# Embedding lookups and a dot-interaction tower: table loads in 112 and 13 partitions, paired splits, two other work orders

## The chip, the cores and the metric

One core of a Trainium2 chip runs the whole kernel. The metric is the device time of one execution in microseconds: the median of three runs is 602.64 (601.25 to 604.51). Work is done by five engines with their own instruction streams: PE (matrix products and transposes), DVE and ACT (elementwise work), POOL (here: gathers, each issued as an indirect DMA) and SP (here: plain DMAs). They wait for each other through semaphores.

## The reference

For each of 2048 samples, 32 table rows of 256 numbers are looked up by id, all 496 dot products of pairs of rows are formed, 16 dense features are appended, and a tower of three layers follows:

```
e = stack([tbl_f[ids[:, f]] for f in range(32)], axis=1)     # 2048 x 32 x 256
z = dots of all pairs i < j of the 32 rows                   # 2048 x 496
h = concat([z, dense_ctx], axis=1)                           # 2048 x 512
h = relu(h @ W_top1 + b_top1)                                # 512
h = relu(h @ W_top2 + b_top2)                                # 256
y = h @ W_top3                                               # 1
```

The tables have 1000, 1250 or 12500 rows. All arithmetic is in float32.

## The kernel before

**Tiles.** The samples are worked off in 16 tiles of 128. A tile's work is a list of items, written out by hand in `schedule` (lines 31 to 45); PE, DVE and ACT walk through the same list in the same order. An item of period t is one of these:

- `c0` to `c7`: a unit of three or four gathered fields of tile t is turned (transposed, L349) on PE into a PSUM buffer. DVE copies its first half of 128 columns and ACT the second to `turned` (L486).
- `l0` to `l4`: a hot field of tile t is looked up without a gather: 48 bfloat16 products (L362) of a one-hot matrix with the table's three parts, which lie in SBUF. DVE and ACT copy the result in the same way (L486), then DVE makes the one-hot matrix of the next tile's same field (L494, 8 instructions).
- `d0` to `d7`: an eighth of the dots of tile t-1 (L380, 64 products each, 512 in all). After d7 DVE transposes the dots (L512, two instructions), copies the dense features and one part of the pairs (L265), and ACT copies the other part.
- `f`, `1.m`, `2.m`, `3`: the tower of tile t-2 (L392, L401, L415, L423).

Periods 0 and 1 have lists of their own, since there is nothing to dot or to feed to the tower yet; the last tile's dots and tower follow in a list without `c` and `l`.

**Hot fields.** Five of the 1000-row tables are kept in SBUF; tile 0 uses three of them as hot fields (29 fields are gathered), all other tiles five (27 are gathered). Each table is laid over 125 partitions of 8 rows. It comes in two half loads of 125 partitions by 4 rows (500 KB, L283), ten in all, into eight staging buffers, which are the space of `turned[1]`. Each half is split into three bfloat16 parts that add up to the float32 value: ACT casts (L571), DVE subtracts (L499), ACT casts the rest (L573), DVE subtracts again (L501). `split(0)` stands ahead of period 0; split n follows the n-th `c` item of tile 0, and the last ones follow c7. The first use of `turned[1]`, c0 of tile 1, waits until all ten are split.

**Gathers.** POOL issues one indirect DMA per gathered field (L331), 434 in all, into a ring of seven row buffers, each holding a unit. A unit's gathers wait until the unit seven places earlier has been turned by PE (semaphore `ring_ready`).

**PSUM ring.** Turned units and lookups share two PSUM buffers; PE waits on `ring_moved` until DVE and ACT have copied the item two places earlier.

**SP's queue.** The order of the DMAs is: the ids of tile 0, the table starts, half loads 0 and 1, the hot ids of tile 0 (broadcast to 125 partitions), half load 2, the ids of all other tiles, the hot ids of tile 1, half loads 3 to 9 (8 and 9 wait for a staging buffer), biases, dense features, and the weights. Then, for each tile, the hot ids of tile t+2 and the store of a finished row of results.

Of the kernel before, what the change touches and what calls it, by code (L numbers as in the profile page):

```python
# [8 lines left out]
I32 = mybir.dt.int32  # L9
# [7 lines left out]
LOADED = 8  # L17
# [13 lines left out]
def schedule(t, n_tiles):  # L31

    if t == 0:
        order = "c0 c1 c2 c3 c4 c5 l0 c6 l1 c7 l2"
    elif t == 1:
        order = "d0 d1 d2 d3 d4 d5 d6 d7 c0 l0 c1 l1 c2 c3 l2 c4 l3 c5 c6 l4 c7"
    elif t < n_tiles:  # L40
        order = ("c0 d0 f l0 c1 d1 1.0 1.1 d2 c2 l1 d3 c3 1.2 1.3 d4 c4 l2 d5 c5 2.0 2.1 d6 "
                 "c6 l3 d7 3 c7 l4")
    else:
        order = "d0 f d1 1.0 d2 1.1 d3 1.2 d4 1.3 d5 2.0 d6 2.1 d7 3"
    return [(x[0], int(x[1:].lstrip(".") or 0)) for x in order.split()]
# [58 lines left out]
def dlrm_tower(nc, dense, ids, starts, table, table_rows, fields, w1, b1, w2, b2, w3, out):  # L104
# [17 lines left out]
    LOADS = 2 * HOT  # L122
# [30 lines left out]
    with ExitStack() as ctx:  # L153
# [30 lines left out]
        loaded = [flat[:, u * VH * D:(u + 1) * VH * D].rearrange("p (v d) -> p v d", d=D) for u in range(LOADED)]  # L184
        parts = sb("parts", [VP, PARTS, HOT, VC, D], BF16)
        hot_ids = [sb(f"hot_ids{u}", [VP, HOT, P], I32) for u in range(2)]
# [54 lines left out]
        def table_of(j):  # L241


            first = sum(table_rows[:fields[j // 2]])
            rows_of = table[first:first + V, :].rearrange("(p c) d -> p c d", c=VC)
            return rows_of[:, j % 2 * VH:(j % 2 + 1) * VH, :]

        def part(k, j):


            return parts[:, k, j // 2, j % 2 * VH:(j % 2 + 1) * VH, :]

        def split_after(t, k):


            n = cold_no[t, k] + 1
            return [n] if n < UNITS else range(n, LOADS) if n == UNITS else []

# [15 lines left out]
        def _(sp):  # L274
            def load_hot_ids(t):
                sp.dma_start(hot_ids[t % 2][:].rearrange("p h s -> p (h s)"),  # L276
                             ids_hot[t:t + 1, :].to_broadcast([VP, HOT * P])).then_inc(hot_ids_landed[t % 2], 16)

            def load_table(j):
                if j >= LOADED:  # L280

                    sp.wait_ge(parts_made_dve, 2 * (j + 1 - LOADED))
                sp.dma_start(loaded[j % LOADED], table_of(j)).then_inc(table_landed[j % LOADED], 16)  # L283

            sp.dma_start(ids_all[:, 0:1, :], ids_cold[:, 0:1, :]).then_inc(ids_landed[0], 16)
            sp.dma_start(starts_sb[:], starts).then_inc(ids_landed[0], 16)
            load_table(0)
            load_table(1)
            load_hot_ids(0)
            load_table(2)  # L290
            sp.dma_start(ids_all[:, 1:, :], ids_cold[:, 1:, :]).then_inc(ids_landed[1], 16)  # L291
            load_hot_ids(1)
            for j in range(3, LOADS):
# [183 lines left out]
        def move_turned(eng, copy, c, t, kind, k):  # L477
            use, slots = use_no[t, kind, k], fields_of(t, kind, k)
            eng.wait_ge(ring_ready, DC * use + (1 + c))
            if use == uses_before(1):  # L480

                eng.wait_ge((parts_made_act, parts_made_dve)[c], 2 * LOADS)
# [7 lines left out]
        def _(dve):  # L490
            def make_one_hot(t, h, end):
                dve.wait_ge(hot_ids_landed[t % 2], 16 * (t // 2 + 1))
                for v in range(VC):
                    last = dve.tensor_scalar(one_hot[:, v, h:end, :], hot_ids[t % 2][:, h:end, :], row_no[:, v:v + 1], None, ALU.is_equal)  # L494
# [73 lines left out]
        def _(act):  # L568
            def split(j):
                act.wait_ge(table_landed[j % LOADED], 16 * (j // LOADED + 1))  # L570
                act.copy(part(0, j), loaded[j % LOADED]).then_inc(parts_made_act, 1)  # L571
                act.wait_ge(parts_made_dve, 2 * j + 1)
                act.copy(part(1, j), loaded[j % LOADED]).then_inc(parts_made_act, 1)  # L573
# [22 lines left out]
            for t in range(TILES + 1):  # L596
                for kind, k in schedule(t, TILES):
                    if kind in "cl":
                        move_turned(act, act.copy, 1, t, kind, k)
                    if kind == "c":  # L600
                        for j in split_after(t, k):
                            split(j)
# [57 lines left out]
```

## Time and profile before

| what | value |
|---|---|
| median of three runs | 602.64 us |
| profiled execution | 600.93 us |
| its span, first to last instruction | 598.7 us |
| PE busy with products | 538.8 us (90%) |
| POOL busy | 420.1 us (70%) |
| DVE busy | 283.8 us (47%) |
| ACT busy | 170.6 us (28%) |
| chain that ended last | PE 72%, DMA 11%, POOL 7%, issue 4% |
| mean granted TensorE clock | 0.977 |

Busy time leaves out register work, semaphores and the issuing of plain DMAs. An engine's idle time is put down to what ended it; "issue" means that the profile shows nothing that it waited for. Rows give times in microseconds from the start of the span.

### The profile page before, as it was taken

What the parts mean: (1) busy time and instruction counts of PE and PEld (TensorE: products, weight loads), DVE (VectorE), ACT (ScalarE), POOL (GpSimd) and SP (SyncE); (2) the same over time, 40 slices, a digit from 0 to 9 for tenths busy, and PEclk for the clock granted to TensorE, in tenths of its full rate; (3) what the DMA queues carried; (4) which work ended last, traced back from release to release, by engine and by line L of the source; (5) the groups of instructions that cost most, each with busy time, mean ns of one, the idle gap of its engine ahead of it and who ended that gap; (6) DMA issues with size and microseconds to landing.
All of it is one profiled execution on the core that took longest, in us unless ns stands there. A gap on an engine that the chain in (4) does not pass through costs nothing.

```text
span 598.7 us, 29606 instructions
## 1 busy us (share of the span) xinstructions
PE 538.8 (90%) x13701; PEld 505.5 (84%) x13701; DVE 283.8 (47%) x911; ACT 170.6 (28%) x355; POOL 420.1 (70%) x441
## 2 busy tenths in 40 slices
PE   0347378999999999999999999999999999999997
PEld 0236368999999999999999999998999899899986
DVE  1576617446454645546464546454464635353212
ACT  2444303222222222232322222222323223222312
POOL 6777727777777777777777777777777777777600
PEclk9997759999999999999999999999999999999999
DMA  5556723334343343434343434434343434333300
GB/s 145 192 198 198 247 64 104 109 108 130 107 125 109 113 124 108 130 109 130 107 129 107 127 108 115 123 109 130 109 130 109 130 108 124 111 106 107 100 4 2
DMA packets 27302, 71.03 MB, mean 119 GB/s; under 512 B 9638, under 2 KB 9786, under 8 KB 27052
## 3 DMA queue, kind: packets, MB, share of 16 engines
q0 software_dynamic: 20832, 56.91, 33.5%
q1 hardware_dynamic: 6348, 12.24, 5.7%
q8 instruction: 108, 1.77, 1.2%
q14 instruction: 14, 0.11, 0.1%
HBM read 69.11 MB, written 0.01 MB: 115 GB/s over the span
## 4 chain that ended last, share of the span: by engine, by line
PE 72%; DMA 11%; POOL 7%; issue 4%; SPq 2%; DVE 2%; ACT 1%; POOLq 0%
PE ring_ps L362 28%; PE dots_ps L380 15%; PE ring_ps L349 14%; PE feat_ps L401 9%; DMA turned<-in_table 8%; POOL rows L331 7%; PE hid_ps L415 3%; DMA rows<-in_table,ids_all 3%; PE feat_ps L392 1%; SPq L291 1%; DVE one_hot L494 1%; PE hid_ps L423 1%; SPq L283 1%; SPq L276 0%; PE ring_ps L440 0%
## 5 line engine op out<-in xcount | busy, mean ns | idle before, releaser
L331 POOL DMA_INDIRECT rows<-in_table,ids_all x434 | 419.3, 966 | 144.8 <-issue 120.9
L362 PE MATMUL ring_ps<-one_hot,parts 125*128 125x128 bf16 x3744 | 227.3, 222 | 8.9 <-DVE turned L486 8.9
L362 PEld LDWEIGHTS ring_ps<-one_hot,parts 125*128 125x128 bf16 x3744 | 220.7, 99 | 10.8 <-issue 7.5
L486 ACT COPY turned<-ring_ps 128x128 f32<-128x128 f32 (+2 forms) x206 | 108.1, 526 | 327.2 <-PE ring_ps L349 165.1
L486 DVE COPY turned<-ring_ps 128x128 f32<-128x128 f32 (+2 forms) x206 | 107.2, 527 | 186.0 <-PE ring_ps L349 117.5
L494 DVE TENSOR_SCALAR one_hot<-hot_ids,row_no 125x128 bf16<-125x128 int32 (+2 forms) x600 | 129.4, 304 | 60.8 <-PE ring_ps L362 59.8
L349 PE MATMUL ring_ps<-ident,rows 128*128 128x128 f32 x868 | 127.2, 289 | 31.8 <-DMA rows<-in_table,ids_all 31.7
L349 PEld LDWEIGHTS ring_ps<-ident,rows 128*128 128x128 f32 x868 | 98.1, 147 | 40.8 <-DMA rows<-in_table,ids_all 20.1
L380 PE MATMUL dots_ps<-turned 128*32 128x32 f32 x8192 | 108.7, 202 | 14.6 <-DVE turned L486 7.5
L380 PEld LDWEIGHTS dots_ps<-turned 128*32 128x32 f32 x8192 | 91.9, 113 | 33.4 <-issue 12.4
L401 PE MATMUL feat_ps<-feats,w_sb 128*128 128x128 f32 x480 | 60.7, 279 | 0.0
L401 PEld LDWEIGHTS feat_ps<-feats,w_sb 128*128 128x128 f32 x480 | 56.0, 192 | 0.8
L512 DVE STREAM_TRANSPOSE squares<-dots_ps 128x512 f32<-128x512 f32 x32 | 20.9, 690 | 29.9 <-PE dots_ps L380 29.9
L415 PE MATMUL hid_ps<-hid,w_sb 128*128 128x128 f32 x240 | 29.6, 276 | 0.5 <-ACT hid L588 0.5
L415 PEld LDWEIGHTS hid_ps<-hid,w_sb 128*128 128x128 f32 x240 | 28.0, 192 | 0.7 <-ACT hid L588 0.7
L588 ACT ACTIVATE hid<-feat_ps,b_sb 128x128 f32<-128x128 f32 x60 | 17.1, 368 | 25.3 <-PE feat_ps L401 25.3
L499 DVE TENSOR_TENSOR turned<-turned,parts 125x1024 f32<-125x1024 f32 x10 | 12.2, 1221 | 15.6 <-ACT parts L571 15.6
L501 DVE TENSOR_TENSOR parts<-turned,parts 125x1024 bf16<-125x1024 f32 x10 | 12.7, 1268 | 11.1 <-ACT parts L573 11.1
L571 ACT CAST parts<-turned 125x1024 bf16<-125x1024 f32 x10 | 10.4, 1045 | 21.9 <-DMA turned<-in_table 21.9
L593 ACT ACTIVATE hid<-hid_ps,ends_sb 128x128 f32<-128x128 f32 x30 | 9.4, 364 | 19.5 <-PE hid_ps L415 19.5
L573 ACT CAST parts<-turned 125x1024 bf16<-125x1024 f32 x10 | 10.4, 1045 | 13.5 <-DVE turned L499 13.5
L583 ACT COPY feats<-feat_ps 128x512 f32<-128x512 f32 x15 | 8.8, 585 | 11.1 <-PE feat_ps L392 11.1
(36 smaller groups left out, 69.9 us busy)
## 6 DMA issues: line engine op xcount, KB each, us to landing
rows<-in_table,ids_all POOLq DMA_INDIRECT x434
turned<-in_table SPq DMA_DIRECT2D x10, 500.0 KB
hot_ids<-in_ids SPq DMA_DIRECT2D x16, 312.5 KB
w_sb<-in_W_top SPq DMA_DIRECT2D x1, 1024.0 KB
w_sb<-in_W_top SPq DMA_DIRECT2D x1, 512.0 KB
out<-y_row SPq DMA_DIRECT2D x16, 0.5 KB
ids_all<-in_ids SPq DMA_DIRECT2D x1, 240.0 KB, 21.5
dense_sb<-in_dense_ctx SPq DMA_DIRECT2D x1, 128.0 KB, 18.7
```

Source lines behind the costliest of these rows:

```text
L331: pool.indirect_dma_start(rows[n % ROWS][:, a, :], None, table, bass.IndirectOffsetOnAxis(ap=ids_all[:, t, f:f + 1], axis=0),).then_inc(ro ...
L349: last = pe.transpose(ring_ps[use % RING][:, c, a, :], rows[n % ROWS][:, a, c * P:(c + 1) * P], ident[:])
L362: last = pe.matmul(ring_ps[use % RING][:, c, 0, :], parts[:, x, h, v, c * P:(c + 1) * P], one_hot[:, v, h, :], start=(v == 0 and x == 0), ...
L380: last = pe.matmul(dots_ps[q * SQ:(q + 1) * SQ, g, :], x, x, start=(c == 0), stop=(c == DC - 1))
L401: last = pe.matmul(hid1_ps[:, m, :], w1_sb[:, c, m * P:(m + 1) * P], feats[:, c, :], start=(c == 0), stop=(c == FC - 1))
L415: last = pe.matmul(hid2_ps[:, m, :], w2_sb[:, c, m * P:(m + 1) * P], hid1[:, c, :], start=(c == 0), stop=(c == C1 - 1))
L486: copy(turned[t % 2][:, c, :, slots[0]:slots[-1] + 1], ring_ps[use % RING][:, c, 0:len(slots), :].rearrange("p f s -> p s f")).then_inc(ri ...
L494: last = dve.tensor_scalar(one_hot[:, v, h:end, :], hot_ids[t % 2][:, h:end, :], row_no[:, v:v + 1], None, ALU.is_equal)
L499: dve.tensor_tensor(loaded[j % LOADED], loaded[j % LOADED], part(0, j), ALU.subtract).then_inc(parts_made_dve, 1)
L501: dve.tensor_tensor(part(2, j), loaded[j % LOADED], part(1, j), ALU.subtract).then_inc(parts_made_dve, 1)
L512: dve.transpose(squares[:, rows_j.start * N:rows_j.stop * N].rearrange("p (j i) -> p j i", i=N), dots_ps[:, :, rows_j].rearrange("p s j -> ...
L588: act.activation(hid1[:, m, :], hid1_ps[:, m, :], ACT.Relu, bias=b1_sb[:, m:m + 1]).then_inc(hid1_moved, 1)
```

## The change

Five things differ. (1) A table is one load over all of its 8 rows a partition, but in two DMAs, one of partitions 0 to 111 and one of partitions 112 to 124; there are four staging buffers of a whole table, and the fifth table waits for the first to be split. (2) The looked-up ids are broadcast to 128 partitions and read on 125. (3) A table is split in two halves that go side by side through the steps: both halves are cast, both subtracted, both cast, both subtracted. Table 0 is split ahead of period 0, tables 1 to 4 behind c0, c2, c4 and c5 of tile 0. (4) Period 1 mixes the dots with the turns and lookups, and period 0 has its lookups one item earlier. (5) The last tile has its lookups l2, l3 and l4 earlier, and c7 is its last item. On SP, the hot ids of tile 0 come behind table 0, and the ids of the other tiles behind table 1.

```diff
-LOADED = 8
+LOADED = 4
+SPLIT = 112
+
+SPLIT_AFTER = [("c", 0), ("c", 2), ("c", 4), ("c", 5)]
@@ schedule
     if t == 0:
-        order = "c0 c1 c2 c3 c4 c5 l0 c6 l1 c7 l2"
+        order = "c0 c1 c2 c3 c4 l0 c5 l1 c6 l2 c7"
     elif t == 1:
-        order = "d0 d1 d2 d3 d4 d5 d6 d7 c0 l0 c1 l1 c2 c3 l2 c4 l3 c5 c6 l4 c7"
+        order = "d0 c0 d1 l0 d2 c1 d3 l1 d4 c2 d5 c3 l2 d6 c4 l3 d7 c5 c6 l4 c7"
+    elif t == n_tiles - 1:
+        order = ("c0 d0 f l0 c1 d1 1.0 1.1 d2 c2 l1 d3 c3 1.2 1.3 d4 l2 c4 d5 l3 c5 2.0 2.1 d6 "
+                 "l4 c6 d7 3 c7")
     elif t < n_tiles:
         order = ("c0 d0 f l0 c1 d1 1.0 1.1 d2 c2 l1 d3 c3 1.2 1.3 d4 c4 l2 d5 c5 2.0 2.1 d6 "
                  "c6 l3 d7 3 c7 l4")
@@ buffers
-        loaded = [flat[:, u * VH * D:(u + 1) * VH * D].rearrange("p (v d) -> p v d", d=D) for u in range(LOADED)]
+        loaded = [flat[:, u * VC * D:(u + 1) * VC * D].rearrange("p (v d) -> p v d", d=D) for u in range(LOADED)]
-        hot_ids = [sb(f"hot_ids{u}", [VP, HOT, P], I32) for u in range(2)]
+        hot_ids = [sb(f"hot_ids{u}", [P, HOT, P], I32) for u in range(2)]
@@ sync engine
             def load_table(j):
                 if j >= LOADED:
-                    sp.wait_ge(parts_made_dve, 2 * (j + 1 - LOADED))
-                sp.dma_start(loaded[j % LOADED], table_of(j)).then_inc(table_landed[j % LOADED], 16)
+                    sp.wait_ge(parts_made_dve, 4 * (j + 1 - LOADED))
+                first = sum(table_rows[:fields[j]])
+                rows_of = table[first:first + V, :].rearrange("(p c) d -> p c d", c=VC)
+                for p in (slice(0, SPLIT), slice(SPLIT, VP)):
+                    sp.dma_start(loaded[j % LOADED][p], rows_of[p]).then_inc(table_landed[j % LOADED], 16)
...
             load_table(0)
+            load_hot_ids(0)
             load_table(1)
-            load_hot_ids(0)
-            load_table(2)
             sp.dma_start(ids_all[:, 1:, :], ids_cold[:, 1:, :]).then_inc(ids_landed[1], 16)
             load_hot_ids(1)
-            for j in range(3, LOADS):
+            for j in range(2, HOT):
                 load_table(j)
@@ vector engine
             def split(j):
-                dve.wait_ge(parts_made_act, 2 * j + 1)
-                dve.tensor_tensor(loaded[j % LOADED], loaded[j % LOADED], part(0, j), ALU.subtract).then_inc(parts_made_dve, 1)
-                dve.wait_ge(parts_made_act, 2 * j + 2)
-                dve.tensor_tensor(part(2, j), loaded[j % LOADED], part(1, j), ALU.subtract).then_inc(parts_made_dve, 1)
+                halves_of = halves(loaded[j % LOADED])
+                for u, x in enumerate(halves_of):
+                    dve.wait_ge(parts_made_act, 4 * j + 1 + u)
+                    dve.tensor_tensor(x, x, part(0, j)[u], ALU.subtract).then_inc(parts_made_dve, 1)
+                for u, x in enumerate(halves_of):
+                    dve.wait_ge(parts_made_act, 4 * j + 3 + u)
+                    dve.tensor_tensor(part(2, j)[u], x, part(1, j)[u], ALU.subtract).then_inc(parts_made_dve, 1)
...
-                    if kind == "c":
-                        for j in split_after(t, k):
-                            split(j)
+                    if t == 0 and (kind, k) in SPLIT_AFTER:
+                        split(SPLIT_AFTER.index((kind, k)) + 1)
@@ scalar engine
             def split(j):
-                act.wait_ge(table_landed[j % LOADED], 16 * (j // LOADED + 1))
-                act.copy(part(0, j), loaded[j % LOADED]).then_inc(parts_made_act, 1)
-                act.wait_ge(parts_made_dve, 2 * j + 1)
-                act.copy(part(1, j), loaded[j % LOADED]).then_inc(parts_made_act, 1)
+                act.wait_ge(table_landed[j % LOADED], 32 * (j // LOADED + 1))
+                halves_of = halves(loaded[j % LOADED])
+                for u, x in enumerate(halves_of):
+                    act.copy(part(0, j)[u], x).then_inc(parts_made_act, 1)
+                for u, x in enumerate(halves_of):
+                    act.wait_ge(parts_made_dve, 4 * j + 1 + u)
+                    act.copy(part(1, j)[u], x).then_inc(parts_made_act, 1)
```

`halves(x)` gives the first four and the last four rows of each partition.

## Rows read from the trace of the kernel before

**Rows 1.** Busy time, share of the span and instructions of each engine.

```profile
PE 538.8 (90%) x13701; PEld 505.5 (84%) x13701; DVE 283.8 (47%) x911; ACT 170.6 (28%) x355; POOL 420.1 (70%) x441
```

**Rows 2.** Groups by line: busy us, mean ns | idle us before them, what ended it.

```profile
L331 POOL DMA_INDIRECT rows<-in_table,ids_all x434 | 419.3, 966 | 144.8 <-issue 120.9 <-PE ring_ps L349 17.1 <-PE ring_ps L362 4.6
...
L380 PE MATMUL dots_ps<-turned 128*32 128x32 f32 x8192 | 108.7, 202 | 14.6 <-DVE turned L486 7.5 <-issue 7.0
...
L486 DVE COPY turned<-ring_ps 128x128 f32<-128x128 f32 (+2 forms) x206 | 107.2, 527 | 186.0 <-PE ring_ps L349 117.5 <-PE ring_ps L362 68.5
...
L499 DVE TENSOR_TENSOR turned<-turned,parts 125x1024 f32<-125x1024 f32 x10 | 12.2, 1221 | 15.6 <-ACT parts L571 15.6
```

**Rows 3.** POOL in order of time: start us, us, instruction [idle before <-releaser].

```profile
3.67 1.10 POOL L331 DMA_INDIRECT rows<-in_table,ids_all  x1 [2.11 <-DVE ids_all L533]
...
75.05 0.95 POOL L331 DMA_INDIRECT rows<-in_table,ids_all  x1 [0.30 <-issue]
86.76 0.94 POOL L331 DMA_INDIRECT rows<-in_table,ids_all  x1 [10.76 <-PE ring_ps L349]
...
564.68 0.94 POOL L331 DMA_INDIRECT rows<-in_table,ids_all  x1 [0.30 <-issue]
```

**Rows 4.** Chain that ended last, in order of time: start us, us, what.

```profile
115.33 1.98 PE feat_ps L401 x16
...
378.65 1.98 PE feat_ps L401 x16
...
400.31 4.69 DMA rows<-in_table,ids_all
```

**Rows 5.** Stretches: length, busy us (count) of each engine, granted clock, DMA share, GB/s.

```profile
70.30:84.60 14.30, 8.05 (x513) 7.54 (x514) 1.52 (x8) 0.00 (x0) 4.48 (x5) 0.50 0.48 135
84.60:108.00 23.40, 21.39 (x296) 20.71 (x297) 14.68 (x53) 6.43 (x13) 16.07 (x17) 0.94 0.31 89
```

**Rows 6.** Table loads to c0 of tile 1 in time; SP's queue to 75 us.

```profile
1.68 0.70 SPq L283 DMA_DIRECT2D turned<-in_table  x2
...
65.31 1.04 ACT L571 CAST parts<-turned 125x1024 bf16<-125x1024 f32 x1 [0.92 <-DMA turned<-in_table]
...
70.33 2.44 PE L380 MATMUL dots_ps<-turned 128*32 128x32 f32 x144 [7.05 <-DVE turned L486]
...
84.51 1.97 PE L349 MATMUL ring_ps<-ident,rows 128*128 128x128 f32 x8
...
q1 hardware_dynamic: 4633, 8.09, 30.0%
```

**Rows 7.** DVE's splits and one-hots beside POOL's gathers, in order of time.

```profile
17.92 1.22 DVE L499 TENSOR_TENSOR turned<-turned,parts 125x1024 f32<-125x1024 f32 x1 [1.79 <-ACT parts L571]
17.97 2.00 POOL L331 DMA_INDIRECT rows<-in_table,ids_all  x1 [0.30 <-issue]
...
20.26 1.27 DVE L501 TENSOR_TENSOR parts<-turned,parts 125x1024 bf16<-125x1024 f32 x1 [1.11 <-ACT parts L573]
20.27 0.95 POOL L331 DMA_INDIRECT rows<-in_table,ids_all  x1 [0.31 <-issue]
...
28.78 5.16 DVE L494 TENSOR_SCALAR one_hot<-hot_ids,row_no 125x384 bf16<-125x384 int32 x16
...
54.11 1.70 DVE L494 TENSOR_SCALAR one_hot<-hot_ids,row_no 125x128 bf16<-125x128 int32 x8
```

**Rows 8.** The end of the last gathered tile, in order of time.

```profile
557.11 0.87 PE L349 MATMUL ring_ps<-ident,rows 128*128 128x128 f32 x6 [0.28 <-DMA rows<-in_table,ids_all]
...
568.96 1.31 DVE L512 STREAM_TRANSPOSE squares<-dots_ps 128x512 f32<-128x512 f32 x2 [1.66 <-PE dots_ps L380]
...
569.95 2.85 PE L362 MATMUL ring_ps<-one_hot,parts 125*128 125x128 bf16 x48
...
570.74 0.54 DVE L486 COPY turned<-ring_ps 128x384 f32<-128x384 f32 x1
...
573.31 0.75 PE L380 MATMUL dots_ps<-turned 128*32 128x32 f32 x64 [0.51 <-issue]
```

More of the change, by code:

```diff
@@ L121, in dlrm_tower @@
     VH = VC // 2
-    LOADS = 2 * HOT
     DG = SQ // 8
@@ L239, in made_by, with halves @@
             return one_hots.index((t, h)) + 1
[L241 to L246, printed above, removed]
+        def halves(x):
+            return [x[:, u * VH:(u + 1) * VH, :] for u in range(2)]
         def part(k, j):
[L251 to L257, printed above, removed]
+            return halves(parts[:, k, j, :, :])
         def pick(copy, half):
@@ L276, in load_hot_ids @@
                 sp.dma_start(hot_ids[t % 2][:].rearrange("p h s -> p (h s)"),
-                             ids_hot[t:t + 1, :].to_broadcast([VP, HOT * P])).then_inc(hot_ids_landed[t % 2], 16)
+                             ids_hot[t:t + 1, :].to_broadcast([P, HOT * P])).then_inc(hot_ids_landed[t % 2], 16)
             def load_table(j):
                 if j >= LOADED:
-                    sp.wait_ge(parts_made_dve, 2 * (j + 1 - LOADED))
-                sp.dma_start(loaded[j % LOADED], table_of(j)).then_inc(table_landed[j % LOADED], 16)
+                    sp.wait_ge(parts_made_dve, 4 * (j + 1 - LOADED))
[3 more added lines that the diff above has]
+                    sp.dma_start(loaded[j % LOADED][p], rows_of[p]).then_inc(table_landed[j % LOADED], 16)
             sp.dma_start(ids_all[:, 0:1, :], ids_cold[:, 0:1, :]).then_inc(ids_landed[0], 16)
@@ L480, in move_turned @@
             if use == uses_before(1):
-                eng.wait_ge((parts_made_act, parts_made_dve)[c], 2 * LOADS)
+                eng.wait_ge((parts_made_act, parts_made_dve)[c], 4 * HOT)
             if t > 1 and use == uses_before(t):
@@ L493, in make_one_hot @@
                 for v in range(VC):
-                    last = dve.tensor_scalar(one_hot[:, v, h:end, :], hot_ids[t % 2][:, h:end, :], row_no[:, v:v + 1], None, ALU.is_equal)
+                    last = dve.tensor_scalar(one_hot[:, v, h:end, :], hot_ids[t % 2][0:VP, h:end, :], row_no[:, v:v + 1], None, ALU.is_equal)
                 last.then_inc(one_hot_made, end - h)
             def split(j):
-                dve.wait_ge(parts_made_act, 2 * j + 1)
-                dve.tensor_tensor(loaded[j % LOADED], loaded[j % LOADED], part(0, j), ALU.subtract).then_inc(parts_made_dve, 1)
-                dve.wait_ge(parts_made_act, 2 * j + 2)
-                dve.tensor_tensor(part(2, j), loaded[j % LOADED], part(1, j), ALU.subtract).then_inc(parts_made_dve, 1)
+                halves_of = halves(loaded[j % LOADED])
[5 more added lines that the diff above has]
+                    dve.tensor_tensor(part(2, j)[u], x, part(1, j)[u], ALU.subtract).then_inc(parts_made_dve, 1)
             def square(t):
@@ L599, in _ @@
                         move_turned(act, act.copy, 1, t, kind, k)
-                    if kind == "c":
-                        for j in split_after(t, k):
-                            split(j)
+                    if t == 0 and (kind, k) in SPLIT_AFTER:
+                        split(SPLIT_AFTER.index((kind, k)) + 1)
                     if kind == "f":
```

## The prediction

> **What bounds the kernel now.** I read the busy shares first. PE is busy 90% of the span and POOL 70% [rows 1], and that alone would name PE. The groups by line say more: POOL's 434 gathers are 419.3 us busy at 966 ns, and nearly every one is followed by some 0.30 us of "issue", in which POOL waits for nothing that the profile shows [rows 2]. So a gather costs POOL 1.25 us whatever else happens, and 434 of them some 545 us: POOL is as full as PE.
>
> Then I followed POOL alone in order of time. Its first gather starts at 3.67, its 53rd at 75.05, the 54th only at 86.76 after 10.76 us of waiting for PE's L349, and the last ends at 565.62 [rows 3]. (53 is 29 for tile 0 and 4+4+4+3+3+3+3 = 24 for the first seven units of tile 1: seven row buffers, so the eighth unit needs the buffer that tile 1's first unit, c0, gives back.) From 86.76 to the end POOL issues 381 gathers in 478.9 us, 1.257 each, which is 33.9 us for a tile of 27. It has no second stall.
>
> PE by itself is a little quicker. In the chain of waits the layer-1 product of a tile starts at 115.33 and, eight tiles later, at 378.65 [rows 4]: 263.3 / 8 = 32.9 us a tile while PE is the one that is behind. So PE gains 1.0 us a tile on POOL. It starts tile 2 late, catches up, and from about 400 on waits for landed rows [rows 4]; the end of the kernel is POOL's last gather (565.62) and a tail of 33.1 us. Therefore 10.46 us (10.76 less the usual 0.30) are the one thing in POOL's row that can be taken away, and what PE does early counts only if it is over 10 us late by the end.
>
> Why POOL stalls: the last half-table reaches ACT at 65.31, the first dots of tile 0 run at 70.33, all eight dots groups run before c0, and c0 is turned at 84.51 [rows 6]. Those 14.3 us hold only 8.05 us of matmuls at a granted clock of 0.50 (1.2 GHz) [rows 5].
>
> **The change, part by part.**
>
> *Second period mixed.* c0 of tile 1 moves from behind d7 to behind d0. The dots take 14.3 us for eight groups, so one takes 1.8 us: even if d0 still started at 70.33, c0 would be turned by about 74 (1.8 and 2.0 us), before POOL is through unit 14 at 76.0. The stall goes: -10.46 us on POOL, and with POOL without any other stall all later gathers come that much earlier. Nothing on POOL takes its place: the next gather would wait for PE only if PE fell 27 gathers, 34 us, behind.
>
> *Table loads.* The ten loads start at 1.68 [rows 6] and the last is used at 65.31. All packets of their queue up to 75 us took 30.0% of 16 engines, 360 engine-us for 8.09 MB; the tables' 5.12 MB are 228 of these by size. Spread evenly over 16 engines that is 14 us, so the new loading takes between 14 us and the present 60. The sum needs neither end: with the slow end the mixed order alone removes the stall, as just worked out. I take a time near the quick end, since the tile's end is then set by others: POOL issues tile 0's 29 gathers until about 43 (29 times 72.3/53 = 1.365), and DVE has ten subtractions of 1.22 and ten of 1.27, the one-hots of 5.16 and three of 1.7, and eleven copies of 0.53 [rows 2, 7], 42 us from the first table on. First dots of tile 0 at about 55 (47 to 70). PE then reaches tile 2 at 55 + 30 = 85 (23.4 us for tile 1's turns and lookups [rows 5] and 6.8 for 512 dots, 108.7 x 512 / 8192 [rows 2]), before POOL has its rows there.
>
> The fifth table waits for all four pieces of table 0. Queued behind it on SP are the weights, the biases and the hot ids of tile 2, all wanted after 80; hidden. The 625 KB broadcasts and the ids go the same way, at nothing.
>
> *Splits in pairs of halves.* As many instructions of the same size: 10 casts twice on ACT, 10 + 10 subtractions on DVE. What they cost POOL is the unknown. A gather that starts while L499 runs is held: L499 runs from 17.92 to 19.14, the gather of 17.97 takes 2.00 instead of 0.95, and ends 0.83 after L499 [rows 7]. One that starts with L501 (20.26 and 20.27) takes 0.95, so L501 isn't seen to hold it. All such holds together: 53 gathers from 3.67 to 76.00 are 72.3 us, less 53 x 0.95 and 52 x 0.30 leaves 6.4 us, 0.6 for each of ten L499. Now the two L499 of a table run one behind the other, 2.5 us, and the L501 behind them, as ACT works ahead. If a held gather gets in between two of them, one hold of 0.6 and up to 0.4 behind it is paid per table, 3 to 5 us in all: a gain of 1.4 to 3.4. If it is held over both L499, the mean hold is 2.45 - 0.6 = 1.85, times five 9.3: a loss of 2.9. If also over the L501, see the rivals. I take zero, between the first two, because one subtraction lasts as long as a gather's period (1.22 and 1.25), so letting in one gather at each boundary costs little more than now.
>
> The Trainium skill, SBUF — State Buffer, "Who interferes with whom", says that a VectorE instruction with two SBUF inputs and a GpSimd one that reads SBUF exclude each other for a whole instruction. By that rule L501 holds as L499 does; the trace agrees for L499 (2.00 us) and not for L501 (0.95). By it the sum would be between 1 us better, with a gather let in at each boundary, and the slower rival.
>
> *Last tile's lookups first.* l2, l3, l4 each go before c4, c5, c6, so c7 is the last item and l4 no longer. The work of PE is the same; the wait of 0.28 at 557.11 [rows 8] is filled by l2. Now DVE's copy of c7 stands behind the transposes of the dots: in before these start at 568.96 and that copy ends at 571.28, 2.3 later, hidden behind l4. With l4 moved ahead, the last dots group ends at about 571.3 (568.96 + 2.85, less some 0.5 of waits filled), c7's copy at 573.6, and the next dots start then instead of 573.31. +0.3 us; from -2.8 (l4 wholly hidden in a wait) to +1.3.
>
> **Sum.** Against the profiled execution, 600.93 (span 598.7 and 2.2 around it): -10.5 + 0 + 0.3 = 590.8. The median shown is 602.64, 1.7 above it, so the forecast for a median is 592.5, -1.7%.
>
> **Rivals.**
>
> *PE becomes the bound* (the loads gain nothing, and the mixed dots don't run closer). Without the stall PE would have to finish tile 15 at 572.8 - 10.5 = 562.3; 14 tiles at 32.9 are 460.6, so it must start tile 2 before 101.7. If it starts at 108 as now [rows 5], the kernel ends 6.3 us later than forecast: 598.8. For it: dots side by side ran at half clock. Against: between other work a tile's dots cost 6.8 us, and 14 us of loading are possible. In the Trainium skill, DMA: Bandwidth & Descriptors, "Why a DMA increments its semaphore by 16 and not by 1", a transfer uses as many engines, up to 16, as divide its rows: 125 rows would have 5, 112 have 16. The 228 engine-us over 5 are 46 us, near the present loading, which speaks against this rival.
>
> *Slower: the pairs shut POOL out.* Where four subtractions run without a gap and no gather gets in, a block lasts 5.0 us and holds POOL 4.4 on average; five of them 22 us, 15.6 more than the 6.4 now. That is 5.1 above what the stall gave: 608.1. It decides from 16.9 us of holding, 3.4 a table. For it: the hold on a gather lasted to L499's very end. Against: one behind L501's start wasn't held, and ACT's part leaves gaps in some pairs.
>
> *The stall stays in another place*: tile 0 ends so late (behind the fifth table or the splits after c5) that c0 is again turned some 10 us after unit 14. It takes first dots at 82 instead of 70: 603.
>
> **How the numbers follow.** Forecast 0.80, PE bound 0.08, POOL shut out 0.08, stall elsewhere 0.04. The forecast's own range is 587.5 (3.4 gained in the splits and 1.6 from the median's scatter) to 597 (2.9 lost, 1.3 in the tail). The stated range goes on to 600 to take in PE's rival. A run can tell 0.5%, 3 us, from no change, so faster means under 599.6: forecast and most of PE's rival, 0.86; same 0.06 (the rest and the stall elsewhere); slower 0.08.
>
> **What would show it.** POOL without any idle stretch over 1 us before its last gather, and that gather ending at about 555; POOL's idle by L349 down from 17.1 to some 6. First dots of tile 0 between 47 and 58, c0 of tile 1 right behind. PE waiting for landed rows from tile 2 on, and less busy though it does the same work; 33.9 us a tile. The lock: gathers over 1.2 us in the first 50 us, their excess against 0.95 summing to about 6. Wrong would be a POOL stall on L349 after tile 0, gathers of 5 us, or PE without a wait for rows in the last ten tiles.

## The result and the profile after

The changed kernel takes 592.86 us (median of four runs, 591.75 to 593.85) against 602.16 (601.25 to 604.51) for the one before in the same runs: a ratio of 0.984, interval 0.981 to 0.987. The forecast was 592.5. The profiled execution took 593.02, its span is 590.8, 7.9 us less than the 598.7 of before.

Busy time first, of the kernel after; it answers to [rows 1].

```profile
PE 535.7 (91%) x13701; PEld 501.0 (85%) x13701; DVE 283.8 (48%) x911; ACT 170.5 (29%) x355; POOL 422.1 (71%) x441
```

By shares almost nothing happened: every engine is about as busy as before. The groups by line of the kernel after (busy us, mean ns | idle us before them and what ended it) show where the time was; the first answers to [rows 2].

```profile
L331 POOL DMA_INDIRECT rows<-in_table,ids_all x434 | 421.3, 971 | 134.1 <-issue 121.2 <-PE ring_ps L349 9.4 <-DVE ids_all L536 2.2
...
L501 DVE TENSOR_TENSOR turned<-turned,parts 125x1024 f32<-125x1024 f32 x10 | 11.8, 1224 | 10.1 <-ACT parts L575 10.1
...
L504 DVE TENSOR_TENSOR parts<-turned,parts 125x1024 bf16<-125x1024 f32 x10 | 12.0, 1236 | 0.0
```

POOL's idle time before its gathers fell from 144.8 to 134.1, by 10.7 us, and its busy time in them rose from 419.3 to 421.3, by 2.0. (L501 and L504 are what L499 and L501 were before.)

The same two kernels in order of time: start us, us, instruction, [idle before <-releaser]. These lines of the kernel after answer to [rows 3, 6, 8].

```profile
3.76 1.10 POOL L331 DMA_INDIRECT rows<-in_table,ids_all  x1 [2.20 <-DVE ids_all L536]
...
60.88 0.76 PE L380 MATMUL dots_ps<-turned 128*32 128x32 f32 x64 [1.29 <-DVE turned L486]
61.58 1.09 PE L349 MATMUL ring_ps<-ident,rows 128*128 128x128 f32 x8
...
91.09 1.09 PE L349 MATMUL ring_ps<-ident,rows 128*128 128x128 f32 x8
...
556.06 0.95 POOL L331 DMA_INDIRECT rows<-in_table,ids_all  x1 [0.30 <-issue]
...
562.15 1.31 DVE L515 STREAM_TRANSPOSE squares<-dots_ps 128x512 f32<-128x512 f32 x2 [0.41 <-PE dots_ps L380]
...
563.92 0.54 DVE L486 COPY turned<-ring_ps 128x384 f32<-128x384 f32 x1
...
564.51 0.76 PE L380 MATMUL dots_ps<-turned 128*32 128x32 f32 x64 [1.22 <-DVE turned L486]
...
569.25 0.26 PE L380 MATMUL dots_ps<-turned 128*32 128x32 f32 x6 [0.91 <-issue]
```

The first dots of tile 0 come at 60.88 instead of 70.33, and c0 of tile 1 is turned right behind them at 61.58 instead of 84.51, long before POOL, through its 53rd gather at 77.93, wants its buffer back. POOL has no idle stretch over 0.3 us between its first gather and its last. The last one ends at 557.01, 8.6 us before the 565.62 of before. The tail behind it is 33.79 us where it was 33.07. So the span's loss is -8.6 + 0.7 = -7.9.

The chain of waits of the kernel after, in order of time, where [rows 4] had PE alone until about 400, and under it the group of waits of PE's turning matmuls (us in total, times, the longest):

```profile
98.18 1.98 PE feat_ps L401 x16
...
158.77 4.24 DMA rows<-in_table,ids_all
163.05 1.09 PE ring_ps L349 x8
```

```profile
PE ring_ps L349 <- DMA rows<-in_table,ids_all: 38.7, 19, 15.6
```

Of the 38.7 us, 30.1 are PE's first four waits, for the rows of tile 0; the other 15 stand at 163.05 and later. From tile 4 on the chain returns to POOL again and again: PE has caught up and waits for landed rows. Its share of the chain fell from 72% to 51%, POOL's rose from 7% to 25%, though PE is still the engine with the largest busy share.

### The profile page after: what moved, and what is told of

It reads as the page before. It is cut to its first block, busy times and chain, and to the rows that moved or that the text cites. A ratio compares the mean times of both kernels' runs of the same rounds, so it can differ in the third digit from the quotient of the medians.

```text
span 590.8 us, 29606 instructions
## 1 busy us (share of the span) xinstructions
PE 535.7 (91%) x13701; PEld 501.0 (85%) x13701; DVE 283.8 (48%) x911; ACT 170.5 (29%) x355; POOL 422.1 (71%) x441
## 4 chain that ended last, share of the span: by engine, by line
PE 51%; POOL 25%; DMA 10%; issue 9%; DVE 4%; ACT 1%; SPq 0%; DVEq 0%
POOL rows L331 25%; PE ring_ps L362 18%; PE ring_ps L349 11%; PE dots_ps L380 10%; DMA rows<-in_table,ids_all 9%; PE feat_ps L401 7%; PE hid_ps L415 3%; DVE one_hot L494 1%; DVE turned L501 1%; DVE parts L504 1%; DVE turned L486 0%; DVE squares L515 0%; PE feat_ps L392 0%; PE hid_ps L423 0%; PE ring_ps L440 0%
## 5 line engine op out<-in xcount | busy, mean ns | idle before, releaser
L331 POOL DMA_INDIRECT rows<-in_table,ids_all x434 | 421.3, 971 | 134.1 <-issue 121.2
L486 ACT COPY turned<-ring_ps 128x384 f32<-128x384 f32 (+2 forms) x206 | 108.4, 527 | 344.6 <-PE ring_ps L349 172.4
L486 DVE COPY turned<-ring_ps 128x384 f32<-128x384 f32 (+2 forms) x206 | 107.7, 528 | 207.5 <-PE ring_ps L349 126.3
L349 PE MATMUL ring_ps<-ident,rows 128*128 128x128 f32 x868 | 125.8, 287 | 39.0 <-DMA rows<-in_table,ids_all 38.7
L349 PEld LDWEIGHTS ring_ps<-ident,rows 128*128 128x128 f32 x868 | 96.8, 145 | 48.7 <-DMA rows<-in_table,ids_all 27.1
L380 PE MATMUL dots_ps<-turned 128*32 128x32 f32 x8192 | 106.1, 200 | 4.0 <-DVE turned L486 2.9
L380 PEld LDWEIGHTS dots_ps<-turned 128*32 128x32 f32 x8192 | 89.3, 110 | 23.1 <-issue 6.8
L401 PE MATMUL feat_ps<-feats,w_sb 128*128 128x128 f32 x480 | 60.7, 279 | 0.0
L501 DVE TENSOR_TENSOR turned<-turned,parts 125x1024 f32<-125x1024 f32 x10 | 11.8, 1224 | 10.1 <-ACT parts L575 10.1
L504 DVE TENSOR_TENSOR parts<-turned,parts 125x1024 bf16<-125x1024 f32 x10 | 12.0, 1236 | 0.0
```

The source lines that it names most:

```text
L331: pool.indirect_dma_start(rows[n % ROWS][:, a, :], None, table, bass.IndirectOffsetOnAxis(ap=ids_all[:, t, f:f + 1], axis=0),).then_inc(ro ...
L349: last = pe.transpose(ring_ps[use % RING][:, c, a, :], rows[n % ROWS][:, a, c * P:(c + 1) * P], ident[:])
L380: last = pe.matmul(dots_ps[q * SQ:(q + 1) * SQ, g, :], x, x, start=(c == 0), stop=(c == DC - 1))
L401: last = pe.matmul(hid1_ps[:, m, :], w1_sb[:, c, m * P:(m + 1) * P], feats[:, c, :], start=(c == 0), stop=(c == FC - 1))
L486: copy(turned[t % 2][:, c, :, slots[0]:slots[-1] + 1], ring_ps[use % RING][:, c, 0:len(slots), :].rearrange("p f s -> p s f")).then_inc(ri ...
L501: dve.tensor_tensor(x, x, part(0, j)[u], ALU.subtract).then_inc(parts_made_dve, 1)
```

## The experiments

All ratios are to the kernel before, run beside it on the same chip. The first four take the change apart.

**The mixed order alone**, put into the kernel before:

```
-        order = "d0 d1 d2 d3 d4 d5 d6 d7 c0 l0 c1 l1 c2 c3 l2 c4 l3 c5 c6 l4 c7"
+        order = "d0 c0 d1 l0 d2 c1 d3 l1 d4 c2 d5 c3 l2 d6 c4 l3 d7 c5 c6 l4 c7"
```

> The kernel before with the mixed order of period 1 and nothing else of the change. Theory A (POOL's row of gathers sets the end; what was gained is its one stall): c0 of tile 1 is turned by about 74, before POOL is through unit 14 at 76, so POOL has no idle stretch over 1 us, its last gather ends at 555 to 556, and the time is 590 to 594, about that of the whole change. Rival B (the quick table loads made the gain): tile 0 still ends at 70, PE starts tile 2 after 102 and stays behind to the end: 597 to 600.

591.77 us, ratio 0.982 (0.980 to 0.983), the whole of the gain. Its trace in order of time, and its gathers by line:

```profile
70.33 1.08 PE L380 MATMUL dots_ps<-turned 128*32 128x32 f32 x64 [8.10 <-DVE turned L486]
71.34 1.97 PE L349 MATMUL ring_ps<-ident,rows 128*128 128x128 f32 x8
...
85.30 0.94 POOL L331 DMA_INDIRECT rows<-in_table,ids_all  x1 [0.53 <-PE ring_ps L349]
```

```profile
L331 POOL DMA_INDIRECT rows<-in_table,ids_all x434 | 420.1, 968 | 134.2 <-issue 120.3 <-PE ring_ps L349 6.9 <-PE ring_ps L362 4.9
```

The first dots run as late as before (70.33), and the stall is gone all the same: 0.53 us is the longest idle that is left, and POOL's idle sum is that of the full change. Its last gather ends 9.7 us earlier. What counted was the place of c0, not the time of the dots.

**The other parts without the mixed order** (the line above turned back in the kernel after):

> The whole change, but period 1 in its old order (eight dots groups ahead of c0). Theory A: with first dots at 61, eight groups (8 to 14 us) and c0's 2 us end at 71 to 77, and POOL needs c0's buffer at 78 to 79: no stall, or one of under 1 us, and 592 to 594 as with the mixed order. Rival C (the mixed order is what removes the stall): POOL stalls by some 10 us again and the time is 602 to 604.

593.67 us, ratio 0.984 (0.982 to 0.987). Here too POOL doesn't stall (idle 134.0). The trace of PE in order of time, without the mixed order:

```profile
57.64 1.97 PE L380 MATMUL dots_ps<-turned 128*32 128x32 f32 x144 [1.57 <-DVE turned L486]
...
69.59 1.78 PE L380 MATMUL dots_ps<-turned 128*32 128x32 f32 x112 [1.98 <-issue]
71.30 1.97 PE L349 MATMUL ring_ps<-ident,rows 128*128 128x128 f32 x8
```

All eight dots groups run first, but from 57.64 on, so c0 is turned at 71.30, before POOL is through its 53rd gather at 78.06. The mixed order and the rest of the change each remove the same 10.5 us by themselves, and together they gain it once. Which part of the rest does it wasn't tried alone; the next run speaks for the loading. A further sight: the 512 dots take 13.7 us here, 14.3 in [rows 5], while a tile's dots cost 6.8 us of PE's busy time on the mean.

**One transfer of 125 partitions per table**, the rest of the change kept:

```
-                for p in (slice(0, SPLIT), slice(SPLIT, VP)):
-                    sp.dma_start(loaded[j % LOADED][p], rows_of[p]).then_inc(table_landed[j % LOADED], 16)
+                sp.dma_start(loaded[j % LOADED], rows_of).then_inc(table_landed[j % LOADED], 16)
...
-                act.wait_ge(table_landed[j % LOADED], 32 * (j // LOADED + 1))
+                act.wait_ge(table_landed[j % LOADED], 16 * (j // LOADED + 1))
```

> The whole change, but each table comes in one DMA of 125 partitions instead of two of 112 and 13. Theory A: loading takes some 50 us again, tile 0 ends at 70 or later, c0 is turned behind the first dots group before POOL stands still; POOL's last gather as in the changed kernel (557), time 592 to 597 (the upper end if PE starts tile 2 after 102 and does not catch up). Rival B: 598 to 603. If the split into 112 and 13 does nothing to the loading, the first dots come at 61 as in the changed kernel.

598.87 us, ratio 0.994 (0.992 to 0.995): most of the gain is gone, and the time lies in the range of rival B and not of theory A. This kernel's ACT, PE and POOL in order of time (its lines stand one lower than in the kernel after), and its gathers by line:

```profile
41.07 1.99 ACT L574 CAST parts<-turned 125x1024 bf16<-125x1024 f32 x2 [7.22 <-DMA turned<-in_table]
...
52.73 1.99 ACT L574 CAST parts<-turned 125x1024 bf16<-125x1024 f32 x2 [5.95 <-DMA turned<-in_table]
...
63.17 1.99 ACT L574 CAST parts<-turned 125x1024 bf16<-125x1024 f32 x2 [5.21 <-DMA turned<-in_table]
...
76.46 0.97 PE L379 MATMUL dots_ps<-turned 128*32 128x32 f32 x64 [1.56 <-DVE turned L485]
...
85.82 0.94 POOL L330 DMA_INDIRECT rows<-in_table,ids_all  x1 [3.40 <-PE ring_ps L348]
```

```profile
L330 POOL DMA_INDIRECT rows<-in_table,ids_all x434 | 422.3, 973 | 138.3 <-issue 117.0 <-PE ring_ps L348 12.9 <-PE ring_ps L361 5.8
```

ACT waits for each table, and one of 1 MB comes every 10 to 13 us; in the kernel after no cast waits for a load but the first. The first dots slip to 76.46. c0 is still turned in time, but POOL stalls 3.4 us at 85.82 for the buffer of the next unit, c1, even with the mixed order, and tile 2 is only reached at 107.09. The last gather ends at 562.20, 5.2 later than after; the tail is 34.0.

The prediction's threshold for PE as the bound was 101.7, and its price for it 598.8. Both seem met, but POOL's row alone makes up the 5.2: its first gather starts 0.5 later, its idle time after that is 3.7 longer, and its gathers are busy 1.0 longer (422.3 against 421.3). PE catches up here too and waits for landed rows again, first at 494.20. So the kernel isn't later because PE is late at the end, as rival B has it, but because POOL was held up early. The mixed order thus needs a loading in time: with whole tables in one transfer the ratio is 0.994, with the old loading in ten half-tables it was 0.982.

The Trainium skill, DMA: Bandwidth & Descriptors, "Why a DMA increments its semaphore by 16 and not by 1", says that a transfer is spread over the largest number of engines, up to 16, that divides its rows; 125 would get 5, 112 get 16. The waits agree with its direction (10 to 13 us a table against none to be seen). The same page, under "Rules for kernel authors", advises against two transfers to disjoint partition halves, because each half uses all 16 engines anyway. By the section named first a transfer of 125 rows doesn't, and here the cut into 112 and 13 is worth 6 us of the kernel.

**The last tile's old order**, the rest of the change kept:

```
-    elif t == n_tiles - 1:
-        order = ("c0 d0 f l0 c1 d1 1.0 1.1 d2 c2 l1 d3 c3 1.2 1.3 d4 l2 c4 d5 l3 c5 2.0 2.1 d6 "
-                 "l4 c6 d7 3 c7")
```

> The whole change without the last tile's own order. Theory A (c7's copy stands behind the transposes of the dots once l4 is moved): 0.3 to 0.7 us quicker than the changed kernel, 592.2 to 592.6; from POOL's last gather to the end 33.1 us instead of 33.8. Rival D (lookups ahead fill waits): 0.5 to 1 us slower than the changed kernel.

592.69 us, ratio 0.984 (0.982 to 0.986): the same as with the new order, so neither theory's difference came. PE in order of time in this kernel, and the tail of the changed kernel in its second profile (the run e11 below: length, busy us of PE, PEld, DVE, ACT, POOL, clock, DMA share, GB/s):

```profile
566.41 0.75 PE L377 MATMUL dots_ps<-turned 128*32 128x32 f32 x64 [0.51 <-issue]
```

```profile
558.52:591.72 33.20, 27.24 (x822) 23.79 (x820) 6.37 (x16) 7.37 (x20) 0.00 (x0) 1.00 0.03 7
```

Its last gather ends at 558.73, 7.68 before these dots; with the new order it is 7.50 (557.01 to 564.51), before the change 7.69 (565.62 to 573.31). From there to the end of the span it is 26.5, 26.3 and 25.4. That looks like 0.2 us gained by the new order and 0.9 lost behind it. But the changed kernel's second profile has 7.87 and 25.3, and a tail of 33.20 where the first has 33.79 and this kernel 34.16. Both differences are within what two executions of one kernel show, so the order is worth nothing that can be told.

The next two ask what bounds the changed kernel.

**A lighter PE**: three of four layer-1 products are left out for tiles 0 to 13; the group of these products falls from 60.7 us of PE to 23.4.

```
+                chunks = 1 if n < TILES - 2 else FC
-                for c in range(FC):
+                for c in range(chunks):
...
-                                     start=(c == 0), stop=(c == FC - 1))
+                                     start=(c == 0), stop=(c == chunks - 1))
```

> The whole change, with three quarters of the first layer's products left out for tiles 0 to 13 (what is computed there is then not the reference's tower); the last two tiles keep theirs, so the tail is the same. PE has 2.8 us less to do a tile, 39 us in all. Theory A (from tile 4 on POOL's gathers set the pace): no change that can be measured, 591.5 to 593.5, POOL's last gather still ends at about 557, PE waits 40 us longer for landed rows. Rival E (PE is the bound): 553 to 565.

594.1 us, ratio 0.985 (0.982 to 0.988): nothing gained; it lies 0.6 above the range that was expected. The waits of PE's turning matmuls for rows in this kernel:

```profile
PE ring_ps L349 <- DMA rows<-in_table,ids_all: 67.0, 43, 15.7
```

Most of the 37.3 us that PE no longer computes it waits out, 67.0 us instead of 38.7. The last gather ends at 558.01, no earlier.

**Fewer gathers**: of the first unit of each of tiles 2 to 15 one field is not gathered, 14 gathers in all, so these tiles compute with a stale row.

```
+    def gathered(t, k):
+        return len(units(t, N)[k]) - (t >= 2 and k == 0)
...
-                for a, f in enumerate(units(t, N)[k]):
+                for a, f in enumerate(units(t, N)[k][:gathered(t, k)]):
```

> The whole change, with one gather of each of tiles 2 to 15 left out (an old row is used in its place): 14 gathers, 17.5 us of POOL, 0 on PE. Theory A: POOL's last gather comes up to 17.5 us earlier, but a tile then costs POOL 32.6 us and PE 32.9, so PE takes over: tile 2 at 91 and 14 tiles of 32.9 end at 552 instead of 562, some 10 us quicker, 578 to 584. Rival E (PE is the bound already): 592 to 594.

578.54 us, ratio 0.960 (0.957 to 0.963), and the last gather ends at 539.44, 17.6 us earlier for 14 gathers at 1.25 (17.5). POOL is the bound of the changed kernel, and the full value of each gather is paid back at POOL's end. But the tail grew to 38.1 us. The stretch from the last gather to the end, first of the kernel after, then of this one (length, busy us of PE, PEld, DVE, ACT, POOL, clock, DMA share, GB/s):

```profile
557.01:590.80 33.79, 27.04 (x819) 23.48 (x817) 6.36 (x16) 7.39 (x20) 0.00 (x0) 1.00 0.03 7
```

```profile
539.44:577.50 38.06, 31.59 (x881) 28.03 (x878) 7.36 (x18) 8.37 (x22) 0.00 (x0) 1.00 0.03 7
```

The 4.3 us of the 17.6 that are not gained stand there as 4.6 us more of PE's work: PE is behind now, and so the next bound, close to the first.

The rest asks what the splits cost, since POOL's busy time rose by 2.0 us. In the kernel after, in order of time, DVE's subtractions beside POOL's gathers:

```profile
9.55 2.36 DVE L501 TENSOR_TENSOR turned<-turned,parts 125x1024 f32<-125x1024 f32 x2 [5.99 <-ACT parts L575]
10.17 1.43 POOL L331 DMA_INDIRECT rows<-in_table,ids_all  x1 [0.30 <-issue]
11.89 2.40 DVE L504 TENSOR_TENSOR parts<-turned,parts 125x1024 bf16<-125x1024 f32 x2
11.90 0.95 POOL L331 DMA_INDIRECT rows<-in_table,ids_all  x1 [0.30 <-issue]
13.16 1.96 POOL L331 DMA_INDIRECT rows<-in_table,ids_all  x1 [0.30 <-issue]
...
48.25 2.33 DVE L501 TENSOR_TENSOR turned<-turned,parts 125x1024 f32<-125x1024 f32 x2
48.56 2.84 POOL L331 DMA_INDIRECT rows<-in_table,ids_all  x1 [0.30 <-issue]
```

A gather that is held by a subtraction ends 0.82 us behind it: the one of 10.17 behind the first of its pair (9.55 + 1.2 + 0.8), the one of 48.56 behind both (50.58 + 0.82). And L504 holds as L501 does: the gather of 13.16, begun 0.07 us after the second L504 (its line merges two, the second from 13.08 on), took 1.96. Only one that starts almost together with a subtraction, like that of 11.90, 0.01 us after it, slips through. In the ten traces of kernels that subtract from SBUF alone, 65 gathers start within 0.03 us of a subtraction and take 0.95; the next later one starts 0.034 us after it and takes 2.00, and from there on each ends some 0.82 us or more behind the subtraction. Each subtraction that one of them slips into lasts 1.26 to 1.28 us, all others 1.20 to 1.23: the gather that slips in holds the subtraction for some 0.05 us.

The slip is the case that the prediction had read as "isn't seen to hold" [rows 7], and there it was no accident. A gather held by L499 ends 0.82 behind it and the next starts 0.30 later; ACT's cast brings L501 1.11 behind L499. So in the kernel before a gather always met L501 within 0.02 us of its start, the one place where it is let through, and L501's 1.27 us against L499's 1.22 were the sign of it.

**The halves one behind the other** (cast, subtract, cast, subtract for a half, then for the next):

```
-                    dve.wait_ge(parts_made_act, 4 * j + 1 + u)
+                    dve.wait_ge(parts_made_act, 4 * j + 1 + 2 * u)
...
-                for u, x in enumerate(halves_of):
-                    dve.wait_ge(parts_made_act, 4 * j + 3 + u)
+                    dve.wait_ge(parts_made_act, 4 * j + 2 + 2 * u)
```

so that DVE's two loops over the halves become one, and ACT's likewise.

> The whole change, but the two halves of a table go through the four steps one after the other, as before. Theory A (gathers that start during a subtraction are held to its end, and the pairs made this worse by 2 us): holds sum to some 6.4 us instead of 8.4, 590.5 to 592; tile 0's end later by a few us, hidden. Rival F (each subtraction holds the same in either order): 592.5 to 593.5.

593.78 us, ratio 0.986 (0.984 to 0.988); the expectation was wrong. Gathers by line of this kernel, and one of the ten holds in it, each on the first subtraction of a half:

```profile
L331 POOL DMA_INDIRECT rows<-in_table,ids_all x434 | 424.0, 977 | 134.1 <-issue 120.1 <-PE ring_ps L349 8.5 <-PE ring_ps L362 3.4
```

```profile
13.48 1.21 DVE L501 TENSOR_TENSOR turned<-turned,parts 125x1024 f32<-125x1024 f32 x1
13.55 1.96 POOL L331 DMA_INDIRECT rows<-in_table,ids_all  x1 [0.30 <-issue]
```

POOL's busy time went up by 2.7 more instead of down, 1.3 of it in the first 53 gathers, beside the splits (the rest is spread over the later ones). Undoing the pairs doesn't give the holds back: what one costs hangs on where in a subtraction the gather happens to start, and five of the ten start within 0.08 us here, nearly the dearest place.

**The rounded part read from PSUM** (the memory that PE writes its results to; tables and parts lie in SBUF, the core's other memory): ACT also copies it into idle PSUM banks, and both subtractions take it from there; the table goes in pieces of 4, 2 and 2 rows to fit.

```
-                    dve.tensor_tensor(x, x, part(0, j)[u], ALU.subtract).then_inc(parts_made_dve, 1)
+                    dve.tensor_tensor(x, x, rounded_ps[u], ALU.subtract).then_inc(parts_made_dve, 1)
...
-                    act.copy(part(0, j)[u], x).then_inc(parts_made_act, 1)
+                        act.copy(part(k, j)[u], x).then_inc(parts_cast, 1)
+                        act.wait_ge(parts_cast, 6 * j + 3 * k + u + 1)
+                        act.copy(rounded_ps[u], part(k, j)[u]).then_inc(parts_made_act, 1)
```

> The whole change, with the rounded part copied by ACT to PSUM as float32 and subtracted from there, in three pieces of 4, 2 and 2 rows: every subtraction has one input in SBUF instead of two. Theory A (the second SBUF input is what holds gathers): no gather over 1.2 us beside a subtraction, POOL's busy time 413 to 415 us instead of 421.3, its last gather at 549 to 550 if it never stalls. ACT has some 27 us more in the first 60, so tile 0 ends at 65 to 75 instead of 61 and PE reaches tile 2 at 95 to 105, too late to follow POOL by the end: 586 to 594. Rival G (holds come from DVE's work as such): gathers are held as now, POOL busy 420 or more, 593 to 597.

589.82 us, ratio 0.981 (0.979 to 0.983), span 586.0. Gathers by line, and a gather inside a subtraction, of this kernel:

```profile
L336 POOL DMA_INDIRECT rows<-in_table,ids_all x434 | 414.2, 954 | 136.5 <-issue 117.9 <-PE ring_ps L354 10.4 <-PE ring_ps L367 6.1
```

```profile
10.72 1.22 DVE L506 TENSOR_TENSOR turned<-turned,dots_ps 125x1024 f32<-125x1024 f32 x1 [7.24 <-ACT dots_ps L585]
11.35 0.95 POOL L336 DMA_INDIRECT rows<-in_table,ids_all  x1 [0.30 <-issue]
...
28.73 0.65 DVE L562 CUSTOM_DVE_ANT_0 ids_all<-starts_sb,ids_all 128x960 uint16<-128x960 uint16 x1
28.85 1.35 POOL L336 DMA_INDIRECT rows<-in_table,ids_all  x1 [0.30 <-issue]
```

The subtraction has the same size and duration (1.22 us) but one input in PSUM, and a gather begun in its middle takes 0.95: no subtraction holds one. POOL's busy time is 7.1 us below that of the kernel after. So it is the second SBUF input that holds gathers. The input in PSUM is also float32 where it was bfloat16, but the type isn't the cause: L562, the addition of the table starts to the ids, has two SBUF inputs and none in bfloat16, and the gather that starts inside it takes 1.35 us and ends 0.82 behind it, in this kernel too. Of the 7.1 us, 2.4 go into POOL's idle time, since ACT's second copies make tile 0 late (first dots 67.51) and a stall of 2.25 us comes back:

```profile
76.44 0.95 POOL L336 DMA_INDIRECT rows<-in_table,ids_all  x1 [2.25 <-PE ring_ps L354]
```

The Trainium skill, SBUF — State Buffer, "Who interferes with whom", has a VectorE instruction with two SBUF inputs and a GpSimd one that reads SBUF shut each other out. The trace agrees, for both subtractions (1.96 and 2.84 us), and the 0.95 beside a PSUM input is the other side of it. The other way round the trace shows far less: a gather that is first holds a subtraction for some 0.05 us, not for its own 0.95.

**PSUM for the first three tables, or two**, the rest as in the kernel after, both with the last tile's old order, and the change once more on their chip.

```
+                    dve.tensor_tensor(x, x, rounded_ps[u] if j < IN_PSUM else part(0, j)[u], ALU.subtract).then_inc(parts_made_dve, 1)
```

> As the kernel with the rounded part in PSUM, for tables 0 to 2 alone; tables 3 and 4 are subtracted from SBUF (in the same three pieces), and the last tile has its old order. Theory A: holds only beside tables 3 and 4, 2 to 4 us, POOL busy 416 to 418; tile 0 ends some 4 us earlier than with all five tables in PSUM, so POOL doesn't stall for PE; POOL's last gather at 551 to 553, 586 to 590. Against it: PE reaches tile 2 after 98 and stays behind, 590 to 593.

> The same with tables 0 and 1 alone in PSUM. Theory A: holds beside three tables, 4 to 6 us, POOL busy 418 to 420, last gather at 553 to 555, 588 to 591; PE reaches tile 2 about as early as in the changed kernel.

> The changed kernel once more, unaltered, on the same chip as the two kernels beside it: 591.5 to 594 by its four runs so far; holds again 7 to 10 us, in pairs, since where a gather stands when a subtraction starts differs from run to run.

Three tables: 588.06 us, ratio 0.975 (0.972 to 0.978). Two: 589.94, ratio 0.976 (0.974 to 0.978). The change: 594.56, ratio 0.985 (0.982 to 0.987), 0.6 above the range expected for it. Gathers by line with three tables, and a gather beside the subtractions of one of its last tables, which still read SBUF:

```profile
L334 POOL DMA_INDIRECT rows<-in_table,ids_all x434 | 416.4, 959 | 134.1 <-issue 121.0 <-PE ring_ps L352 7.0 <-PE ring_ps L365 4.0
```

```profile
45.44 2.46 DVE L507 TENSOR_TENSOR parts<-turned,parts 125x1024 bf16<-125x1024 f32 x3
46.70 1.42 POOL L334 DMA_INDIRECT rows<-in_table,ids_all  x1 [0.30 <-issue]
```

The last tables are cut in the same three pieces as the first, and with both inputs in SBUF they hold again: the cut isn't what frees POOL. Tile 0 is early again (first dots 61.99), no stall, and POOL's busy time is 6.4 below that of the change on this chip (422.8); the last gather ends 6.4 earlier too, 552.08 against 558.52. This is the best version found: it beats the change by 1.1% by the medians of one chip (588.06 to 594.56).

## Why the prediction was right

**The stall (-10.46).** Right in mechanism, place and size: idle before the gathers fell by 10.7, and no new stall came. The order alone does it, as was worked out for the slow end of the loading. What the prediction did not say is that the rest of the change does it too without the mixed order, so that the two are no sum.

**What bounds the kernel.** POOL, then PE close behind. Shown from both sides: 37 us less PE work gave nothing, 14 gathers less gave their 17.6 us at POOL. The PE rival was not met: in the changed kernel tile 2 comes at 91.09. Its price stays untried. With one transfer per table tile 2 came at 107.09 and the kernel took 598.87 where the price was 598.8, but that is chance: POOL's row accounts for the whole of the later end.

**The table loads.** Taken as near the quick end, and so it was: after the first, no cast waits for a load. First dots were forecast at 55 (47 to 70; DVE's terms there add up to 41 us and not to 42) and came at 60.88, and at 58.15 in the second profile: both miss the 47 to 58 that was named as a sign. Tile 2 came at 91 instead of 85; PE waits for rows from tile 4 and not from tile 2 (in the second profile from tile 2, but for 0.2 us). None of that moved the end, as POOL sets it.

**The splits (0).** The term that was mis-sized: +2.0, inside its bounds of -3.4 to +2.9. Of it 1.8 stand in the first 53 gathers, whose time over 0.95 us apiece went from 6.1 to 8.0; it is 6.1 in the run with the mixed order alone too, and 7.7 to 8.4 in the six others whose splits are in pairs and in SBUF. The failed reading was "L501 isn't seen to hold it". It rested on gathers that started within 0.02 us of the subtraction, and such a one is not held; a gather begun further inside is. By the right reading, both subtractions hold, a gather is let in at some boundaries and not at others, and the sum is near what it was because the block of one table is few gathers long. The slower rival (608.1) needed 16.9 us of holding; all of POOL's excess over 0.95 a gather is 421.3 - 412.3 = 9.0.

**The last tile (+0.3).** The mechanism was as told: c7's copy on DVE stands behind the transposes (562.15, then 563.92), and the first of the last dots wait 1.22 us for it. Its size can't be told from zero: -0.2 up to those dots in the first profile, +0.2 in the second. The tail as a whole is 0.7 longer in the first, where PE pauses longer for issue later, in the list that both orders share (0.91 us before 569.25; 0.29 at the same item before, 0.84 with the old order). In the second profile that pause is 0.23 and the tail 33.20, so the 0.7 is scatter between executions and not a cost of the change.

**The sum** of the profiled executions was forecast at -10.2 with -10.5 on POOL; it came out at -7.9, -8.6 on POOL. The 2.0 of the splits is most of the difference, the tail of that one execution the rest. That the median still fell on 592.86 against 592.5 is in part luck: 1.7 us had been allowed between the profiled run and the median, and the profiled run after (593.02) stands at its own median, which hides the 2.3 us.

**The dots in a row.** The prediction counted their half clock for PE's rival. 512 dots in a row take 13.7 us at a mean granted clock of 0.72 [without the mixed order, 57.6 to 71.3 us] and 14.3 at 0.50 [rows 5]. Two blocks of them without the mixed order, and under them a stretch of the kernel after, where the dots are mixed with other work (length, busy us of PE, PEld, DVE, ACT, POOL, clock, DMA share, GB/s):

```profile
57.64:61.86 4.22, 1.90 (x145) 1.57 (x145) 0.00 (x0) 0.00 (x0) 3.26 (x4) 1.00 0.65 199
...
65.58:69.59 4.01, 2.03 (x129) 1.90 (x129) 0.00 (x0) 0.00 (x0) 2.83 (x3) 0.50 0.37 104
```

```profile
70.30:84.60 14.30, 14.29 (x426) 13.53 (x425) 7.22 (x28) 2.92 (x7) 10.65 (x12) 1.00 0.38 106
```

The clock isn't what makes the row slow: 144 dots took 4.22 us at clock 1.00, and blocks of 128 took 3.5 to 4.0 at 0.50 (the first 144 of the kernel before, at 0.50, took 5.35). About half of each block is idle time of PE put down to issue. In both traces a packet of 16 KB on the queue named "instruction" lands 1.3 to 1.6 us before PE goes on, at each of the three gaps (in the run without the mixed order at 60.30, 64.16 and 68.07, before 61.86, 65.58 and 69.59). That points to the supply of instructions; no run altered it, so it isn't shown.

## What to carry to other kernels

Where an engine with a small busy share issues at a fixed pace to the end, count its pace (busy plus issue) and look for its one long idle stretch: each microsecond of it was a microsecond of the kernel here, and doing the single item that gives back its buffer earlier was enough. Two edits that remove the same stall don't add, so price each alone. Before one calls an operation harmless to a neighbour, look for a case in which the neighbour starts in its middle, not at its edge: waits can bring the two to the same edge every time.

## What the runs showed of the hardware

A subtraction of two SBUF operands holds an indirect gather that starts over 0.03 us behind its start until 0.82 us past its end (0.95 became up to 2.84 us), sometimes over two subtractions, for a reason that stays open; a gather that starts within 0.03 us isn't held and lengthens the subtraction from 1.22 to 1.27 us. With one operand in PSUM it holds none, and moving three of five tables' operand there gained 1.1%. A load of 1 MB over 125 partitions came every 10 to 13 us in one transfer, and cut in 112 and 13 kept ahead of every reader but the first. A row of 512 dots with nothing between them took 29 ns a dot where the granted clock was 1.00 and 27 to 37 where it was 0.50, against 13 ns of PE's busy time for one on the mean.
